# Neighbour masks of a graph layer built inside the attention rounds, packed four rows to a word, with the sums in six PSUM banks

### What does this kernel compute?

```python
h = relu(layernorm(x))                      # (4096, 512)
g = (h @ W.T).reshape(n, 8, 64)
e = leaky_relu(e_src[:, None, :] + e_dst[None, :, :], 0.2)
e = where((adj + eye(n) > 0)[:, :, None], e, -inf)
x = x + einsum('ijh,jhd->ihd', softmax(e, axis=1), g).reshape(n, 512)
h = relu(layernorm(x))
mask = adj > 0
agg = mask @ h / maximum(mask.sum(1), 1)
x = x + relu(concat([h @ W_self + b_self, agg @ W_nb + b_nb]) @ W_comb + b_comb)
```

### What does the change do?

Only the masks of the first row block are made in the first block. In each of the first 24 rounds VectorE casts two halves of one row tile of the next row block, TensorE multiplies each 128 x 128 piece of it with `pack` (128 x 32, with the weights of four bytes), so that one f32 word has the bytes of four rows, and ScalarE copies the words as int32 into `mt`. The masks are stored to DRAM from there and are not loaded back for the attention. The 16 sums of a round lie three to a bank in six banks, and the other two banks take the packed words. The first `vals` and score rows are loaded in the first block as soon as they are stored. There the transposes of x have four buffers in place of two.

```diff
-ONE8 = 56.0
+STEP8 = 120.0
+PACK = 4
+WEIGHTS = (64.0, 56.0 * 2 ** 8, 56.0 * 2 ** 16, 56.0 * 2 ** 24)
+QB = 3
+NBK = (2 * KB + QB - 1) // QB
+B_M = 6
...
+        def pack_half(c):
+
+            for j in range(TH):
+                last = nc.tensor.matmul(PS[:, B_M + c, j * P // PACK:(j + 1) * P // PACK], mask[:, c, j * P:(j + 1) * P], pack[:],
+                                        start=True, stop=True)
+            last.then_inc(packed, 1)
...
+            dst = mt32[:, b % 2 * 2 + k // TI, c * TH:(c + 1) * TH, k % TI * w:(k % TI + 1) * w]
+            return dst, PS[:, B_M + c, :].rearrange("p (j w) -> p j w", j=TH)
...
+                    for g in range(NG):
+                        for i in range(2):
+                            sp.wait_ge(vals_out[i], 16 * (g + 1))
+                        load_values(sp, 0, g)
...
-                    for m in range(NT - MD):
-                        mask_tile(MD + m)
-                        for t in range(4 * m // 3, 4 * (m + 1) // 3):
-                            product(t)
-                            if t >= FUSE0:
-                                for n in range(3 * (t - FUSE0), 3 * (t - FUSE0) + 3):
-                                    fuse(n)
+                    for t in range(NT):
+                        product(t)
+                        if t >= FUSE0:
+                            for n in range(3 * (t - FUSE0), 3 * (t - FUSE0) + 3):
+                                fuse(n)
...
+                            if r < (NB - 1) * H and g < 2:
+                                load_half(sp, 2 * (KB + r) + g)
+                            if r % H == 1 and 4 <= g < 6:
+                                store_masks(r // H, g - 4)
...
+                    def build(r, c):
+
+                        b, n = r // H, 2 * (KB + r) + c
...
+                        act.wait_ge(packed, n + 1)
+                        dst, src = packed_words(n)
+                        nc.scalar.activation(dst, src, ACT.Copy).then_inc(stage_ready, 1)
...
+                            if r < (NB - 1) * H and g >= NG - 2:
+                                build(r, g - (NG - 2))
...
+                        if r < (NB - 1) * H and g in (0, 2):
+                            cast(dve, 2 * (KB + r) + g // 2)
...
-                            nc.tensor.matmul(PS[:, k, 0:n], mp[:, g % RING, j, ks].bitcast(FP8), vt[:, t, 0:n],
-                                             start=first, stop=not first, skip_group_check=True)
-                            last = nc.tensor.matmul(PS[:, k, VS:VS + n], mm[:, g % RING, j, ks].bitcast(FP8), vt[:, t, VS:VS + n],
-                                                    start=False, stop=True, skip_group_check=True)
+                            for q in range(QB * k, min(QB * k + QB, 2 * KB)):
+                                first = opens and j == 0 and q == QB * k
+                                branch, o, v = (mp, mm)[q % 2], (q - QB * k) * VS, q % 2 * VS
+                                last = nc.tensor.matmul(PS[:, k, o:o + n], branch[:, g % RING, j, q // 2 * P:(q // 2 + 1) * P].bitcast(FP8),
+                                                        vt[:, t, v:v + n], start=first, stop=not first, skip_group_check=True)
...
+                            if builds and g in (0, 2):
+                                c = g // 2
+                                pe.wait_ge(mask_ready, r * 2 + 2 * KB + c + 1)
+                                pe.wait_ge(stage_ready, r * 2 + 2 * KB + c - 1)
+                                pe.sem_inc(pe_passed, 1)
+                                pack_half(c)
```

### What did one profiled run look like?

How to read it: one execution, slowest core, us unless ns; L and a number is a source line. 1 busy time by engine, 2 the same in 40 slices (tenths; PEclk the granted TensorE clock), 3 DMA queues, 4 the chain that set the end, 5 groups by cost and what they waited for, 6 DMA issues and landing times. The chain is left out here.

```text
span 2027.5 us, 48581 instructions
## 1 busy us (share of the span) xinstructions
PE 1869.9 (92%) x21120; PEld 1400.9 (69%) x21120; DVE 1305.2 (64%) x1650; ACT 1186.3 (59%) x1508; POOL 43.9 (2%) x72
## 2 busy tenths in 40 slices
PE   5778878689999999999999999995999999999999
PEld 3344444389999999999999999992444444444444
DVE  5256755399998999989999899977653122122121
ACT  3666655399999899989999989973554000000000
POOL 0000011000000000000000000000000000000000
PEclk9879989989999999999999999997999999999999
DMA  7479986273323533334333332337532322222210
GB/s 249 166 281 369 384 350 243 99 281 109 108 88 104 192 88 113 108 127 145 108 105 93 104 105 91 109 105 255 171 129 89 125 104 95 97 103 94 97 62 21
DMA packets 101720, 297.43 MB, mean 147 GB/s; under 512 B 13976, under 2 KB 13976, under 8 KB 91384
## 3 DMA queue, kind: packets, MB, share of 16 engines
q1 hardware_dynamic: 76472, 231.89, 33.7%
q0 software_dynamic: 10192, 39.07, 5.4%
q10 hardware_dynamic: 14960, 25.19, 3.4%
HBM read 227.83 MB, written 68.29 MB: 146 GB/s over the span
## 5 line engine op out<-in xcount | busy, mean ns | idle before, releaser
L873 PE MATMUL PS<-vt,mp 128*128 128x130 f16 (+1 forms) x8192 | 940.0, 221 | 36.6 <-DVE mm L805 27.1
L875 PE MATMUL PS<-vt,mm 128*128 128x130 f16 (+1 forms) x8192 | 940.0, 221 | 0.0
L746 ACT ACTIVATE stp<-srow,bias_j 128x1024 fp8e4<-128x1024 f32 x768 | 805.7, 1144 | 94.3 <-DVE o_sb L842 81.0
L873 PEld LDWEIGHTS PS<-vt,mp 128*128 128x128 fp8e4 x8192 | 805.1, 98 | 39.6 <-issue 39.6
L875 PEld LDWEIGHTS PS<-vt,mm 128*128 128x128 fp8e4 x8192 | 805.4, 98 | 0.0
L799 DVE TENSOR_TENSOR mp<-stp,region 128x1024 int32<-128x1024 int32 x256 | 312.9, 1222 | 63.2 <-ACT stp L746 28.1
L805 DVE TENSOR_TENSOR mm<-mp,region 128x1024 int32<-128x1024 int32 x256 | 311.6, 1217 | 0.0
L1199 DVE SCALAR_TENSOR_TENSOR fin<-PS,rdeg,xs 128x512 f32<-128x512 f32 x32 | 24.0, 751 | 339.6 <-PE PS L1180 339.6
L1180 PE MATMUL PS<-gh,m1a 128*128 128x512 f16 x512 | 195.1, 381 | 3.8 <-DVEq L1187 3.8
L783 DVE TENSOR_SCALAR stp<-srow,negd_j 128x1024 uint8<-128x1024 f32 x256 | 191.2, 747 | 10.1 <-DMA srow<-s_rows_dram 10.1
L1180 PE MATMUL PS<-gl,m1a 128*128 128x512 f16 x512 | 195.1, 381 | 0.0
(11 more groups left out here) (134 smaller groups left out, 1232.6 us busy)
## 6 DMA issues: line engine op xcount, KB each, us to landing
vt<-vals_dram SPq DMA_DIRECT2D x256, 272.0 KB, 2.8
adj_in<-in_adj_dram SPq DMA_DIRECT2D x64, 1024.0 KB, 8.2
vals_dram<-parts POOLq DMA_DIRECT2D x16, 1088.0 KB, 9.8
srow<-s_rows_dram SPq DMA_DIRECT2D x32, 512.0 KB, 4.4
xs<-x_self_dram POOLq DMA_DIRECT2D x32, 512.0 KB, 3.9
maskT_dram<-region ACTq DMA_DIRECT2D x4, 2048.0 KB, 13.6
maskT_dram<-region SPq DMA_DIRECT2D x4, 2048.0 KB, 18.9
attn_dram<-o_sb ACTq DMA_DIRECT2D x32, 256.0 KB, 2.0
```

Source lines behind the costliest of these rows:

```text
L746: last = nc.scalar.activation(stp[:, n % SRING, j, :].bitcast(FP8), srow[:, r % 2, :], ACT.Relu, bias=bias_j[:, h, t:t + 1], scale=BIG, sa ...
L873: nc.tensor.matmul(PS[:, k, 0:n], mp[:, g % RING, j, ks].bitcast(FP8), vt[:, t, 0:n], start=first, stop=not first, skip_group_check=True)
L875: last = nc.tensor.matmul(PS[:, k, VS:VS + n], mm[:, g % RING, j, ks].bitcast(FP8), vt[:, t, VS:VS + n], start=False, stop=True, skip_grou ...
```

### What were the times without the change?

| What | Value |
|---|---|
| median of 3 executions | 2024.41 us (2023.33 to 2025.7) |
| profiled execution, its own time and its span | 2029.16 us, 2027.5 us |
| busy over the span | TensorE 92%, VectorE 64%, ScalarE 59% |
| cast of half a row tile of the adjacency (L302, VectorE) | 64 times 1228 ns |
| copy of transposed masks (L464, ScalarE) | 128 times 1026 ns |
| transposes of masks (L565, TensorE) | 74.4 us in all |

### What did the forecast say?

TensorE was taken to bound both the values' stage and the attention. From 2024 us, 112 us saved by an attention start near 300 us and 55 us given back in 24 rounds made 1967 us, range 1938 to 1995.

### Faster or slower?

Run time went down by 4.4%.

The changed kernel took 1934.2 us (median of 4, 1932.8 to 1939.9) beside 2023.9 us for the kernel before: ratio 0.956, interval 0.954 to 0.958, 89.7 us less. The prediction said 1967 us, range 1938 to 1995.

The account below looks back on a forecast made before the run.

Parts of the forecast that it names:

- The main cause of the gain: Values' stage, first value product to first attention matmul: without 24 mask tiles it falls from 267 us to TensorE's own 161 us.
- the earlier start of that stage: First value product, before at 144.4 us: comes about 17 us earlier, as ScalarE stops copying masks between transposes of x.
- The cost in the attention: Attention rounds: 24 rounds each grow by 2.0 us of packs and 0.3 us of waits, 55 us given back.
- TensorE was to stay the limit: Attention rounds: TensorE sets their length, 30.0 us before and 32.3 us with 32 pack matmuls taking 2.0 us.
- VectorE was said to stay just under TensorE: Attention rounds: two casts of 1.23 us exceed VectorE's idle 2.2 us but stay just under TensorE's 32.3 us round.
- The six banks: Sums of an attention round in six PSUM banks: columns and matmuls stay as they are, cost zero.
- The rival: Attention: full VectorE becomes the limit, rounds grow 5 us or more, 120 us, ending at 2032 us; slower given 0.05.

### Why was the prediction right in its direction and stopped short in size?

**The main cause of the gain was named and sized rightly.** The kernel is 89.7 us faster because 24 of the 32 mask tiles no longer stand between the value products, the matmuls that make the rows which the attention sums up. The stage from the first of them to the first attention matmul fell from 267.3 us to 173.0 us. The forecast was that it falls to TensorE's own products: 161 us, and 12 us more to the first attention matmul, 173 us in all. The products took 156.7 us and the rest 16.2 us, so two errors of some 4 us cancel, and that the sum fits to the microsecond is luck. Taking those tiles out of the kernel before (their loads, casts, transposes and copies, with a constant for their masks), and changing nothing else, brought it from 2023.9 us to 1932.1 us, 91.8 us less, the size of the whole measured gain. Everything else in the change happens to cancel: the stage starts 44.7 us earlier, and the attention takes 44.7 us more.

**The step that failed is the earlier start of that stage: forecast 17 us, measured 44.7 us.** That is 27.7 us of the shortfall, and the attention below gives another 10.3 us. (They add up to more than the 33 us between 1967 us and 1934.2 us, as they are read from one execution of the kernel before that ran 5 us above its median.) The reason given was right in kind, ScalarE no longer copies masks between the transposes of x, but the 17 us came without a working; they are about what the copies themselves take, four mask tiles of 4 x 1.03 us. What the copies cost is a loop of waits. The timeline of TensorE before the change, over one step of four x tiles (start us, us, instruction, idle before), and after it:

```profile
62.64 1.96 PE L565 MATMUL PS<-identb,mask 128*128 128x128 bf16 x32
64.44 0.61 PE L544 MATMUL PS<-identf,val 128*128 128x128 f32 x4
68.30 2.30 PE L544 MATMUL PS<-identf,val 128*128 128x128 f32 x8 [3.26 <-ACT val L448]
70.80 1.12 PE L544 MATMUL PS<-identf,val 128*128 128x128 f32 x4 [0.20 <-ACT val L448]
71.84 5.24 PE L554 MATMUL PS<-XTb,Wa 128*16 128x512 f32 x8
77.02 1.96 PE L565 MATMUL PS<-identb,mask 128*128 128x128 bf16 x32
```

```profile
54.14 0.96 PE L161 MATMUL PS<-pack,mask 128*128 128x32 bf16 x32
54.95 1.95 PE L585 MATMUL PS<-identf,val 128*128 128x128 f32 x16
57.46 3.61 PE L594 MATMUL PS<-region,Wa 128*16 128x512 f32 x8 [0.56 <-ACT region L517]
61.00 0.96 PE L161 MATMUL PS<-pack,mask 128*128 128x32 bf16 x32
```

The step, from one mask tile on TensorE to the next, is 14.4 us before and 6.9 us after. Before, TensorE waits 3.3 us for the normalised tiles that stand behind the mask copies in ScalarE's order, and the work behind the wait is slow: eight matmuls for the scores take 5.2 us, at a granted clock of 0.68, instead of 3.6 us at 1.00. The granted clock shows the same over four steps. In these rows the columns are busy us of TensorE, its weight loads, VectorE, ScalarE and GpSimd, then the clock, the DMA share and GB/s; first before, then after:

```profile
62.00:120.00 58.00, 42.81 (x222) 20.06 (x220) 13.43 (x16) 33.33 (x46) 0.00 (x0) 0.74 0.54 196
```

```profile
54.00:81.00 27.00, 24.57 (x221) 12.10 (x221) 17.48 (x24) 15.54 (x25) 0.00 (x0) 1.00 0.88 309
```

As many matmuls, 222 and 221 records, run in 58 us at 0.74 and in 27 us at 1.00, where 1.00 is the level of 2.4 GHz and 0.74 mixes it with that of 1.2 GHz; those of the masks have 128 columns before and 32 after. Which part of the change did this was tried piece by piece. In the changed kernel, going back to two transpose buffers put the first value product 11.5 us later; copying the packed words on ScalarE, 13.7 us later; three more copies of each half's words on VectorE, so that half a tile cost about what it cost unpacked, 17.4 us later. And in the kernel before, moving the unpacked copies to VectorE cut the step to 9.1 us but left the time at 2022.0 us, as the mask tiles behind the steps then waited for VectorE. So all three have a part in it: packed words (0.68 us for half a tile in place of 2.35 us on VectorE), an engine outside the loop, and deeper buffers. The three losses add up to 42.6 us of the 44.7 us, but they were measured one at a time, so that sum is no proof that they are independent.

With the copies of packed words on ScalarE, the trace has 6.39 us in one step in which ScalarE stands still for the packed words, with transposed x tiles ready behind them in its order. That agrees with the Trainium skill, PSUM — Partial Sum Buffer, section Engine vs sequencer instructions: the queues of ScalarE and VectorE are strictly first in, first out.

**The cost in the attention was nearly right in size and wrong in its cause.** Forecast were 24 rounds of 2.3 us more, 55 us; the attention grew by 44.7 us. Inside a row block, by the starts of ScalarE's copies out of PSUM, a round grew by 2.5 us, from 29.3 us to 31.8 us, which would be 60 us in 24 rounds. Against it stands a saving that was not foreseen: around the start of each of the three later row blocks two rounds took 4.7 to 6.2 us more than two others before, and take less than 1 us more now, some 14 us in all. With the casts of the rounds left out, the next two starts cost 5.0 and 3.5 us again, so with the casts this loss seems to hide in waits that are there anyway; no run tried it by itself.

TensorE was to stay the limit, with 2.0 us of packs a round. The packs take 17.2 us for 496, 1.1 us a round: 32 of them run in 0.96 us where 32 transposes took 1.96 us. With as many weights to load, a quarter of the columns halved the time, so it was not the loading of weights, as was assumed, that set the pace of the transposes. The Trainium skill, TensorE: Matmul & The Clock Gate, section Back-to-back issue gap, has for the isolated gap of one matmul about 60 cycles at 1 to 64 columns and 134 at 128. The ratio of the two is 0.45, and in the trace, for matmuls with their weight loads, 0.49.

VectorE was said to stay just under TensorE, but its casts are what lengthens the rounds most. Leaving out the casts and the diagonal, packs and copies still there, brought the changed kernel from 1934.2 us to 1901.3 us, 32.9 us or 1.4 us a round, and TensorE's idle time in 480 us from 25.2 us to 8.4 us. A round inside a row block then takes 30.0 us: of the 2.5 us that it grew, 0.7 us are left with packs and copies, and 1.8 us go with the casts. The wait shows on TensorE as one for ScalarE's copies out of PSUM. One round of ScalarE in the changed kernel shows where these come from:

```profile
528.09 2.15 ACT L773 ACTIVATE acc<-PS 128x390 f32<-128x390 f32 x6
530.12 9.48 ACT L763 ACTIVATE stp<-srow,bias_j 128x1024 fp8e4<-128x1024 f32 x9
539.49 0.59 ACT L785 ACTIVATE region<-PS 128x512 int32<-128x512 f32 x1
...
543.81 3.23 ACT L763 ACTIVATE stp<-srow,bias_j 128x1024 fp8e4<-128x1024 f32 x3 [3.73 <-DVE o_sb L872]
546.95 0.57 ACT L785 ACTIVATE region<-PS 128x512 int32<-128x512 f32 x1
547.43 12.57 ACT L763 ACTIVATE stp<-srow,bias_j 128x1024 fp8e4<-128x1024 f32 x12
559.91 1.80 ACT L773 ACTIVATE acc<-PS 128x393 f32<-128x393 f32 x4
```

ScalarE works for 28.1 of the 31.8 us and waits once, 3.7 us, for VectorE's last division; inside a row block that wait is 1.8 or 2.4 us before the change, and 1.6 to 2.4 us with the casts left out. VectorE is not full either: it idles 1.6 us a round, most of it waiting for ScalarE. So what sets the round is a loop of the two, with the casts in it. That is read from the waits; no run moved ScalarE's wait or its copies of packed words, and none left out the packs alone.

**The six banks show no cost, as said.** In the last row block, which makes no masks, the rounds behind its first two take 29.3 us both before and after, by the starts of ScalarE's copies out of PSUM. No run tried the banks alone.

**The rival**, rounds longer by 5 us or more with VectorE full, was right in naming the engine, but the rounds grew by 2.5 us inside a row block and VectorE kept 1.6 us of idle time a round.

### What carries over to other kernels?

When work leaves a stage where two engines wait for each other in turn, price it by the length of the step in the timeline, waits and lowered clock in it, and not by the busy time of the work that leaves: here 14.4 us became 6.9 us. A copy out of PSUM should stand in the order of an engine that is not in the loop, and packing the data before the copy shortens it: half a mask tile took 0.68 us in place of 2.35 us on VectorE, and 1.1 us for two halves in place of 4.1 us on ScalarE. For work moved into a stage, set what each engine gets against its idle time a round. Here that gives a near tie (2.7 us of casts and diagonal against 2.2 us idle on VectorE, 1.1 us of packs against 0.7 us on TensorE), so it does not name the engine; price each as a rival, with the waits between the engines, and leave out one piece at a time in a run.

### What did the runs show that was not expected?

- Thirty-two matmuls of 32 columns with new 128 x 128 weights each take 0.96 us, 30 ns each; with 128 columns 1.96 us.
- In the changed kernel, two mask copies of 1.1 us together on ScalarE, in place of VectorE, lengthened a step of 6.9 us to 11.0 us, as ScalarE first stood still for 6.4 us.
- With the casts on VectorE, TensorE's idle time was put down to ScalarE (25.2 us in 480 us), and VectorE showed up only as what ScalarE waited for, 3.7 us in a round.
- Around the start of a row block, rounds that took up to 33.6 us before, with 29.3 us for the others, now take at most 32.5 us, with 31.8 us for the others.
